# A data-driven recurrence as one loop instead of three nested ones, with its weights fetched before the branches

### Which function is being tuned?

```python
x = x + _L0_conv_ref(_ln_c(x), ...)                       # attention over pixels
t = _to_tokens(x)
t = t + _L0_ffn_ref(_ln_t(t), ...)                        # recurrence over 33 steps
x = _from_tokens(t, x)
x = x + _L1_conv_ref(_ln_c(x), ...)                       # deformable 3x3 convolution
t = _to_tokens(x)
x = _from_tokens(t + _L1_ffn_ref(_ln_t(t), ...), x)       # mixture of experts

def step(h, p):                                           # inside _L0_ffn_ref
    op = jnp.argmax(h[0, 0, :NOPS])                       # 19 operations
    y = attention(h, p['wq'][op], p['wk'][op], p['wv'][op]) @ p['wo'][op]
    h = jnp.where(p['am'][op], y, h)
    z = jax.nn.relu(h @ p['w1'][op] + p['b1'][op]) @ p['w2'][op] + p['b2'][op]
    h = jnp.where(p['fm'][op], z, h)
    return (h, None)
```

### What was edited?

- The nest becomes one loop of 17 iterations over two steps. Its stride is a register: 1 while the recurrence lives and 18 once the code is NONE (256), so that the loop is left at its next test. The guards by `live` go.
- On SP, the three ffn weight transfers move into `fetch`, right behind the registers and ahead of all branches, with the index limited to the last row. At NONE they are issued too, from a row that isn't used, and SP waits for them.
- A new tile `xs` holds x + u. It is made once before the loop (`summed`, two operations on x and u in SBUF), and in each ffn step from the result in PSUM ahead of u (two 128x256 operations). The sum behind the loop goes, and the later residual reads xs.
- The clearing of semaphores and the two clear signals move on DVE from the end of a step to `begin`, the start of the next one, behind a wait for both halves of xs.
- The last normalization stands behind the loop on PE and DVE instead of in `finish`.
- Fewer fillers: 14 short ones instead of 18 ahead of the loop, 1 long one instead of 3 behind each step, none of the FILL kind, and 2 long ones instead of 4 behind the normalization.

```diff
-NEST = (3, 3, 2)
-assert 2 * NEST[0] * NEST[1] * NEST[2] >= STEPS
-NONE = 4 * STEPS
+ROUNDS = (STEPS + 1) // 2
+NONE = 256
+assert NONE >= 4 * STEPS
...
-FILL = (0, 1)
-LONG = 3
+LONG = 1
...
+        xs = sb("xs", [P, F])
...
+            def fetch(p):
...
                 if body.loads:
                     eng.reg_mul(wi, cur, OPS)
                     eng.reg_add(wi, wi, op)
+                    eng.reg_alu(wi, wi, STEPS * OPS - 1, ALU.min)
+                    body.load(eng, wi, p)
+                    with eng.If_cmp(code, NONE, "IS_GE"):
+                        body.finish(eng, p)
                 eng.reg_add(cur, cur, 1)
 
             eng.reg_mov(cur, 0)
-            eng.reg_mov(live, 1)
-            fetch()
-            with eng.Fori(0, NEST[0]), eng.If_cmp(live, 1, "IS_EQ"), \
-                    eng.Fori(0, NEST[1]), eng.If_cmp(live, 1, "IS_EQ"), eng.Fori(0, NEST[2]):
+            eng.reg_mov(stride, 1)
+            fetch(0)
+            with eng.Fori(0, ROUNDS, stride):
                 for p in range(2):
-                    with eng.If_cmp(live, 1, "IS_EQ"):
-                        with eng.If_cmp(code, NONE, "IS_LT"):
-                            body.begin(eng)
-                            eng.reg_alu(has_ffn, code, 1, ALU.bitwise_and)
-                            eng.reg_alu(has_att, code, 2, ALU.bitwise_and)
-                            with eng.If_cmp(has_att, 0, "IS_NE"):
-                                body.attention(eng, wi, p)
-                            with eng.If_cmp(has_ffn, 0, "IS_NE"):
-                                body.ffn(eng, wi, p, fetch)
-                            with eng.If_cmp(has_ffn, 0, "IS_EQ"):
-                                body.no_ffn(eng, p, fetch)
-                        with eng.If_cmp(code, NONE, "IS_GE"):
-                            body.finish(eng)
-                            eng.reg_mov(live, 0)
+                    with eng.If_cmp(code, NONE, "IS_LT"):
+                        body.begin(eng, p)
+                        eng.reg_alu(has_ffn, code, 1, ALU.bitwise_and)
+                        eng.reg_alu(has_att, code, 2, ALU.bitwise_and)
+                        with eng.If_cmp(has_att, 0, "IS_NE"):
+                            body.attention(eng, wi, p)
+                        with eng.If_cmp(has_ffn, 0, "IS_NE"):
+                            body.ffn(eng, p, fetch)
+                        with eng.If_cmp(has_ffn, 0, "IS_EQ"):
+                            body.no_ffn(eng, p, fetch)
+
+                eng.reg_alu(stride, code, 8, ALU.logical_shift_right)
+                eng.reg_mul(stride, stride, ROUNDS)
+                eng.reg_add(stride, stride, 1)
...
+            def load(self, sp, wi, p):
                 i = sp.snap(wi, min_val=0, max_val=STEPS * OPS - 1)
                 step = lambda name: dr("L0_ffn_ffn_" + name)[bass.ds(i, 1)]
                 sp.dma_start(w1[:, p, :], every_pair(step("w1").rearrange("o c d -> (o c) d"))).then_inc(
                 sp.dma_start(w2b1[:, p, :], step("w2b1").rearrange("o c d -> (o c) d")).then_inc(sem("l_w2_%d" % p), 16)
...
+            def finish(self, sp, p):
+                for name in ("w1", "w2", "b2"):
+                    sp.wait_ge(sem("l_%s_%d" % (name, p)), 16)
...
-            def ffn(self, pe, wi, p, fetch):
-                keep_clock(FILL[p], 7)
+            def ffn(self, pe, p, fetch):
...
                 last.then_inc(sem("l_ffn"), 1)
                 keep_long(LONG, 7)
-                fetch()
+                fetch(1 - p)
...
-            def finish(self, pe):
-                norm_pe(pe, 3, lambda j: (sem("b_x"), j + 1), 0)
-                keep_long(LONG + 1, 5)
...
+            def begin(self, dve, p):
+                dve.wait_ge(sem("l_xs"), J)
+                dve.sem_clear(loop_sems)
+                dve.sem_clear(load_sems[1 - p])
+                dve.sem_inc(sem("clear_pe"), 1)
+                dve.sem_inc(sem("clear_act"), 1)
...
                 dve.wait_ge(sem("l_b2_%d" % p), 16)
                 dve.wait_ge(sem("l_ffn"), 1)
+                for j in range(J):
+                    half = slice(j * N, j * N + N)
+                    nc.vector.scalar_tensor_tensor(out=xs[:, half], in0=ps[:, 4, half], scalar=b2[:, p:p + 1],
+                                                   in1=x[:, half], op0=ALU.add, op1=ALU.add).then_inc(sem("l_xs"), 1)
                 nc.vector.tensor_scalar(u[:, :], ps[:, 4, :], b2[:, p:p + 1], None, ALU.add).then_inc(sem("l_h"), 1)
                 dve.wait_ge(sem("l_h"), 1)
-                self.end(dve, p)
+                dve.wait_ge(sem("l_done"), 1)
 
             def no_ffn(self, dve, p, fetch):
                 self.pick(dve)
-                fetch()
-                self.end(dve, p)
+                fetch(1 - p)
+                summed()
+                for name in ("w1", "w2", "b2"):
+                    dve.wait_ge(sem("l_%s_%d" % (name, p)), 16)
+                dve.wait_ge(sem("l_done"), 1)
...
-            def end(self, dve, p):
-                dve.wait_ge(sem("l_done"), 1)
-                dve.sem_clear(loop_sems)
-                dve.sem_clear(load_sems[p])
-                dve.sem_inc(sem("clear_pe"), 1)
-                dve.sem_inc(sem("clear_act"), 1)
-
-            def finish(self, dve):
-                for j in range(J):
-                    half = slice(j * N, j * N + N)
-                    nc.vector.tensor_tensor(x[:, half], x[:, half], u[:, half], ALU.add).then_inc(sem("b_x"), 1)
-                dve.wait_ge(sem("zero_x"), 5)
-                for j in range(J):
-                    centered, scale = norm_dve(dve, 3, j)
-                    nc.vector.scalar_tensor_tensor(out=xwin[:, j, XTOP:XTOP + H, :],
-                                                   in0=centered.rearrange("p (r c) -> p r c", r=H), scalar=0.0,
-                                                   in1=scale.rearrange("p (r c) -> p r c", r=H),
-                                                   op0=ALU.max, op1=ALU.mult).then_inc(sem("c_u"), 1)
+        def summed():
+
+            for j in range(J):
+                half = slice(j * N, j * N + N)
+                nc.vector.tensor_tensor(xs[:, half], x[:, half], u[:, half], ALU.add).then_inc(sem("l_xs"), 1)
...
-            keep_warm(18, 7)
-            keep_long(LONG, 7)
+            keep_warm(14, 7)
+            keep_long(3, 7)
             recurrent(pe, PEBody())
+            norm_pe(pe, 3, lambda j: (sem("l_xs"), j + 1), 0, src=xs)
+            keep_long(2, 5)
...
-            dve.sem_inc(sem("clear_pe"), 1)
-            dve.sem_inc(sem("clear_act"), 1)
...
+            dve.wait_ge(sem("b_u"), 3)
+            summed()
             recurrent(dve, DVEBody())
+            dve.wait_ge(sem("zero_x"), 5)
+            for j in range(J):
+                centered, scale = norm_dve(dve, 3, j)
+                nc.vector.scalar_tensor_tensor(out=xwin[:, j, XTOP:XTOP + H, :],
+                                               in0=centered.rearrange("p (r c) -> p r c", r=H), scalar=0.0,
+                                               in1=scale.rearrange("p (r c) -> p r c", r=H),
+                                               op0=ALU.max, op1=ALU.mult).then_inc(sem("c_u"), 1)
...
-                nc.vector.scalar_tensor_tensor(out=x[:, half], in0=ps[:, 7, half], scalar=bn[:, 4:5], in1=x[:, half],
+                nc.vector.scalar_tensor_tensor(out=x[:, half], in0=ps[:, 7, half], scalar=bn[:, 4:5], in1=xs[:, half],
```

More of the change, by code:

```diff
@@ L498, in keep_warm, with norm_pe @@
                 nc.tensor.matmul(ps[0:C, bank, 0:2 * C], meanm[:, 0:C], cst[:, 0:2 * C], start=True, stop=True)
-        def norm_pe(pe, i, ready, fills, bank=5, between=None):
+        def norm_pe(pe, i, ready, fills, bank=5, between=None, src=x):
             for j in range(J):
@@ L505, in norm_pe @@
                 pe.wait_ge(*ready(j))
-                nc.tensor.matmul(ps[:, CBANK[j], 0:N], center, x[:, j * N:(j + 1) * N],
+                nc.tensor.matmul(ps[:, CBANK[j], 0:N], center, src[:, j * N:(j + 1) * N],
                                  start=True, stop=True).then_inc(sem("norm_c"), 1)
@@ L539, in recurrent @@
             wi = eng.alloc_register("wi")
-            live = eng.alloc_register("live")
+            stride = eng.alloc_register("stride")
             has_att = eng.alloc_register("has_att")
             has_ffn = eng.alloc_register("has_ffn")
-            def fetch():
+            def fetch(p):
                 body.start(eng)
@@ L673, in attention, with ffn @@
                 att_act(act, "r_", 0.0)
-            def ffn(self, act, wi, p, fetch):
+            def ffn(self, act, p, fetch):
                 act.wait_ge(sem("l_w2_%d" % p), 16)
@@ L683, in ffn @@
                 act.sem_inc(sem("l_done"), 1)
-                fetch()
+                fetch(1 - p)
             def no_ffn(self, act, p, fetch):
                 act.sem_inc(sem("l_done"), 1)
-                fetch()
-            def finish(self, act):
-                pass
```

(3 more changed lines are left out.)

30 lines of the change are left out of this document (13 added, 17 removed).

### What does the profiler show before the change?

The page is one execution under the profiler, slowest core; times in us unless marked ns, Lnnn a source line. Parts: engine busy times, 40 slices in busy tenths (PEclk is TensorE's granted clock), DMA queues, the critical chain, the costliest instruction groups (busy, mean ns, idle before and its releaser), DMA issues.

```text
span 135.6 us, 3195 instructions
## 1 busy us (share of the span) xinstructions
PE 121.6 (90%) x1230; PEld 87.7 (65%) x1231; DVE 72.7 (54%) x147; ACT 68.2 (50%) x121; POOL 24.6 (18%) x32
## 2 busy tenths in 40 slices
PE   6989789998989899999899869999999988989870
PEld 5556555667324325398798658988888977767640
DVE  0089985428452342206999669789594004336241
ACT  3253795278230404304994996978956631246000
POOL 8993000007500000000616005013000000000000
PEclk9999999999999999999999999999999999999999
DMA  4553000000101000000000000000000000000002
GB/s 123 136 78 88 1 0 5 0 0 10 29 0 29 3 7 2 0 5 0 0 0 5 0 0 5 0 5 0 5 2 0 5 2 5 0 0 0 0 0 87
DMA packets 2653, 2.16 MB, mean 16 GB/s; under 512 B 1290, under 2 KB 2346, under 8 KB 2632
## 3 DMA queue, kind: packets, MB, share of 16 engines
q0 software_dynamic: 464, 0.67, 2.6%
q1 hardware_dynamic: 1880, 0.78, 2.1%
q10 hardware_dynamic: 288, 0.42, 1.1%
HBM read 1.60 MB, written 0.26 MB: 14 GB/s over the span
## 4 chain that ended last, share of the span: by engine, by line
PE 58%; DVE 15%; ACT 10%; issue 6%; DMA 5%; SPq 3%; DVEq 0%; ACTq 0%
PE ps L962 9%; PE ps L486 7%; PE ps L493 7%; PE ps L976 4%; DVE smat L898 4%; PE ps L986 4%; PE ps L1275 3%; PE ps L874 3%; DMA bvrow<-in_L_conv_bv 3%; PE ps L286 2%; ACT tx L833 2%; DMA w<-in_L_ffn_ffn_w 2%; PE ps L510 2%; PE ps L636 2%; DVE smatT L719 2%
## 5 line engine op out<-in xcount | busy, mean ns | idle before, releaser
L898 DVE TENSOR_TENSOR smat<-ty,tx 128x1536 f32<-128x1536 f32 (+1 forms) x14 | 21.5, 1555 | 5.2 <-ACT tx L833 5.1
L939 ACT ACTIVATE smatT<-ps 128x1536 f32<-128x1536 f32 x12 | 17.4, 1452 | 8.8 <-PE ps L962 8.6
L962 PE MATMUL ps<-cst,smat 128*128 128x128 f32 x144 | 18.0, 274 | 1.7 <-DVE smat L898 1.4
L962 PEld LDWEIGHTS ps<-cst,smat 128*128 128x128 f32 x144 | 15.8, 140 | 3.0 <-DVE smat L898 2.8
L486 PE MATMUL ps<-cst 128*128 128x256 f32 x62 | 16.0, 384 | 0.0
L486 PEld LDWEIGHTS ps<-cst 128*128 128x128 f32 x62 | 11.0, 190 | 2.0 <-issue 0.7
L493 PE MATMUL ps<-cst 128*128 128x512 f32 x26 | 12.1, 604 | 0.0
L986 PE MATMUL ps<-samp,wc 128*128 128x128 f32 x72 | 11.0, 291 | 0.0
L976 PE MATMUL ps<-smatT,xt 128*32 128x96 f32 x384 | 10.4, 249 | 0.5 <-ACT samp L930 0.4
L986 PEld LDWEIGHTS ps<-samp,wc 128*128 128x128 f32 x72 | 8.9, 190 | 1.6
L976 PEld LDWEIGHTS ps<-smatT,xt 128*32 128x32 f32 x384 | 7.9, 109 | 2.6 <-issue 1.8
(11 more groups left out here) (195 smaller groups left out, 193.7 us busy)
## 6 DMA issues: line engine op xcount, KB each, us to landing
cst<-in_cst ACTq DMA_DIRECT2D x1, 278.0 KB, 4.0
x<-in_x SPq DMA_DIRECT2D x2, 128.0 KB, 3.3
ew<-in_L_ffn_weight POOLq DMA_DIRECT2D x4, 64.0 KB, 2.3
ew<-in_L_ffn_weight POOLq DMA_DIRECT2D x1, 256.0 KB, 4.2
out<-fin SPq DMA_DIRECT2D x2, 128.0 KB, 2.3
cst<-in_cst ACTq DMA_DIRECT2D x1, 129.0 KB, 3.1
w<-in_L_ffn_ffn_w SPq DMA_DIRECT2D x2, 64.0 KB
a<-in_L_conv_w SPq DMA_DIRECT2D x1, 64.0 KB
```

The lines of the kernel that those rows point to most:

```text
L898: return nc.vector.tensor_tensor(smat[:, n % 3, BP * part.start:BP * part.stop, :].rearrange("p u (g r c) -> p (u g) r c", g=DG, c=W), ty[ ...
L939: nc.scalar.activation(smatT[:, n % 2, :, :, :].rearrange("p k g n -> p (k g n)"), ps[:, bank:bank + 3, :].rearrange("p b n -> p (b n)"), ...
L962: last = nc.tensor.transpose(ps[:, bank + u // BP, (u % BP) * P:(u % BP + 1) * P], smat[:, n % 3, u, :], ident)
```

### What were the times without the change?

| what | value |
|---|---|
| median of 3 runs | 137.3 us (136.98 to 137.52) |
| the profiled execution's own time | 137.45 us |
| its span (first to last instruction) | 135.6 us |
| PE, DVE, ACT, POOL busy | 121.6, 72.7, 68.2, 24.6 us |
| stretch of the change, from the last half of u to the convolution | about 31.2 to 57.8 us of the span |

### Faster or slower?

The edit saved 1.1% of the run time.

The kernel after takes 135.95 us (median of 20 executions, 135.17 to 138.11); the kernel before, measured beside it, 137.3 us (20 executions, 136.88 to 137.82). The ratio is 0.989, with a 95% interval of 0.9875 to 0.9909: faster by 1.1%, inside the forecast's range and 0.25 us from its figure.

The account below looks back on a forecast made before the run. PE was taken as held at four places by data, its own fillers or sequencers in branches. Terms +1.4 + 0.15 - 1.45 - 1.8 = -1.7 us from 137.45 gave 135.75, forecast as 135.7; own range 135.1 to 136.4, overall 134.4 to 137.2.

Parts of the forecast that it names:

- the four terms: Changes at first step, between steps, into normalization and into convolution: +1.4, +0.15, -1.45 and -1.8 us.
- 36 or sooner: Sign of a wrong forecast: a first L638 near 36 or sooner, meaning the sums are not late; right was near 37.5.
- Start of the first step: PE's first step: two sums queue behind DVE's held ebcol copy, then clearing and signal, so it starts 1.4 us later.
- the bound of +0.5 for POOL's second clearing: Ahead of the first step: 0.5 us more if POOL's second clearing (35.22 to 35.86) holds the sums.
- its bound of -0.5: First step's term if the ebcol copy is not held in the new run: -0.5 us.
- The boundary between the steps: First to second step: two xs operations (0.80 us) and later clearing outweigh the earlier transfer, adding 0.15 us.
- It would be worth 1.0 if they were away: Between the steps: the earlier weight transfer, hidden by xs operations and later clearing, would gain 1.0 us without them.
- Into the normalization: Second step to L506: one long filler instead of three, x + u ready earlier, PE's loop exit short; -1.45 us.
- Into the convolution: L506 to L1275: with two fewer fillers and no nest, PE starts just behind xwin; -1.8 us.
- The fall of the clock: Rival: PE idles longer around the steps, clock drops to 1.2 GHz, streamed matmuls double; 139.4 us, chance 0.10.
- the weights decide after all: Rival: DVE's sums are not late, first step near 35.7, second nearer its transfer; 133.9 us, chance 0.08.
- A new wait eats the end: Rival: loop exit on PE or DVE costs what fillers cost, normalization 1.4 us later than forecast; 137.1 us, chance 0.13.

Follow-up runs that it names:

- e1: Kernel after, with the ffn weights issued behind SP's branches again, as before the change: 135.38 us, ratio 0.9892 to the kernel before.
- e4: Kernel after, with every filler as the kernel before has them: 138.74 us, ratio 1.0122 to the kernel before.
- e5: Kernel before (nest, late weights, x + u behind the last step), with the fewer fillers of the kernel after: 138.18 us, ratio 1.0001.
- e7: Kernel after, with x + u computed only when no step follows, plus one long filler between the steps: 132.68 us, ratio 0.9671 to the kernel before.
- e9: e7 with the weights issued behind the branches again: 133.39 us, ratio 0.9729 to the kernel before.
- e3: Kernel after, with one long filler added ahead of the first step and two ahead of the second: 135.53 us, ratio 0.9883 to the kernel before.
- e2: Kernel after, with DVE's copy of the small table ebcol moved behind the recurrence: 133.96 us, ratio 0.9744 to the kernel before.
- e6: Kernel after, with x + u computed only when the next code says no step follows, by a DVE branch: 133.45 us, ratio 0.9707 to the kernel before.
- e8: e2 with two long fillers at PE's begin in the second step: 133.77 us, ratio 0.9741 to the kernel before.
- e10: e7 with the copy of the small table moved behind the recurrence as well: 132.81 us, ratio 0.9679 to the kernel before.

### Why was the prediction right, by its steps?

The forecast of 135.7 us stands against 135.95, and its own range of 135.1 to 136.4 held. The mechanism was in the main the predicted one: the earlier transfer is hidden, DVE's clearing behind the sums sets both steps, and the gain lies ahead of the normalization and the convolution. e1 shows the first (ratio 0.9892 with the issue early or late), the brackets with L700 show the second, e4 and e5 the third. Part of the nearness of the number is luck. In the profile the four terms add up to -2.1 us where the forecast has -1.7: one was 0.74 too high, one 0.29 too low, and the sum missed by 0.4. The median is near the forecast all the same, since the profiled execution is the fastest of 20 and the median lies 0.78 us above it; the forecast had no term for that spread. The range, too, was narrower than its bounds: the bounds of the four terms add up to about 132.5 to 138.1, and the prediction does not say how 135.1 to 136.4 follows from them. Two of its signs speak against it in part: the first L638 came at 36.43, nearer to "36 or sooner" than to 37.5, and the granted clock was below 1 between 35 and 56 us.

*Start of the first step: +1.4 predicted, +0.66 measured.* The price of the sums was mis-sized. I had them start behind the end of the held copy, 0.76 us in all. They did not wait for it to end: they start at 31.96, 0.14 us behind the copy's start, and copy and sums end together at 34.95, 0.07 us behind POOL's clearing. From the end of the copy to L638 it is then 1.48 us, as the prediction's 0.05 + 0.3 + 1.1. So 0.76 of the 1.4 was not there, and the bound of +0.5 for POOL's second clearing was not needed either. What the prediction did have is that the copy is the cause: with it moved away, PE starts the step at 35.24 and the term is -0.45 (4.93 against 5.38), as its bound of -0.5 said.

*The boundary between the steps: +0.15 predicted, +0.20 measured.* The sum of 0.80 for the two `xs` operations is the row's (41.44 to u at 42.23) and is what e7 gets back (8.35 to 7.55). "It would be worth 1.0 if they were away" was too high for the early transfer: with them away e9 against e7 finds 0.19 at this boundary, since PE's own sequencer is next in line.

*Into the normalization: -1.45 predicted, -1.16 measured.* Two things that I had not in the sum cost time. The granted clock was at its lower level, 1.2 instead of 2.4 GHz, from 46 to 49.4 us, so the eight L651 matmuls took 3.34 us where the first step's took 2.77. With the clock held this stretch took 6.16 us (e3), -1.35, so the clock cost 0.19 here. And DVE starts the second step's third hidden part 0.38 us late (0.82 us of idle ahead of L721, 0.44 in the first step). This stands in e3 at full clock and with the same numbers, and in e4 and e9, but not in e1, e2, e6, e7, e8 or e10, where both steps show 0.44. The two make 0.57, more than the 0.29 missing; the rest came back at the exit, where L506 starts 0.78 us behind the first `xs` operation and I had 1.06. The rows of e8, first and second step:

```profile
38.58 0.75 DVE L722 TENSOR_SCALAR smatT<-ps,w2b 128x512 f32<-128x512 f32 x1 [0.44 <-DVE topi L762]
...
46.92 0.75 DVE L722 TENSOR_SCALAR smatT<-ps,w2b 128x512 f32<-128x512 f32 x1 [0.44 <-DVE topi L762]
```

In e8's trace DVE's sequencer has a hole of about the same length one instruction later, behind the issue of L722 (its next load, L547, starts at 47.3, and in the first step 0.04 us behind L722), where nobody waits for it. That it moves with the number of instructions ahead of it speaks for the fetch of instructions; no run tested that, and it stays open.

*Into the convolution: -1.8 predicted, -1.81 measured.* L1273 follows `xwin` at once (0.23 us of idle ahead of it, 0.15 behind the end of `xwin`). e4 and e5 show that it takes both the fewer fillers and the new loop.

*The rivals.* The fall of the clock, given 0.10, is in part what happens. Only 1 of 20 executions of the kernel after was at full clock; 12 more had 0.966 to 0.984, at 135.17 to 136.4 us, and seven had 0.942 to 0.957, 1.3 us and more above the median. I had priced it as a whole step at the lower level (+1.9) or none. In the profile it is less, 0.57 us at L651. But the profiled execution of e2, at a mean of 0.956, shows the whole step: the clock is down from 43.3 to 50.9 us, and from the second step to L506 it takes 7.72 us where e8, at full clock, takes 5.78. That is 1.94, the price in the prediction. None of the seven long executions of the kernel after was profiled; that they are of this kind is likely and not shown. My argument against it, that the clock stayed full through a late stretch with PE busy in pieces, was no argument: in the kernel after the like stretch (126 to 133 us) is granted 0.64. This late dent seems not to be the change's: in e6 and e8 it stands alone and makes a mean of 0.979, and 18 of the 35 executions of the kernel before in the experiments' rounds have such a mean (0.979 to 0.984). The rival "the weights decide after all" was priced at 133.9 under the condition that the sums are not late; e2 makes just that condition true and takes 133.96. The price came out and the name did not: in e2 PE goes from its fillers into the first step, and the second still waits for L700 (2.40 us of idle), not for the weights. "A new wait eats the end" did not come: nothing stands between `xwin` and L1273, though the 0.38 us hole is a small one of its kind.

### What carries over to other kernels?

Where a waiting engine is covered twice, by its own fillers and by its sequencer's walk through branches, taking away one cover is worth little (at the convolution 0.1 us lost with fewer fillers alone, 0.4 gained with the new loop alone, 1.8 with both), so such edits are timed as one. A value that only the last pass of a loop needs should be computed under that pass's branch: x + u in every step, with one held copy ahead of it, cost more (2.2%, the filler and the hole counted in) than the whole change brought (1.1%). Before a transfer is issued earlier, look at which bracket ends the wait for it and at how close the next in line is; an early issue is worth what the next in line leaves of it, 0 here with the sums in the way and something below 1 us without them. Fillers are taken out with the clock of every execution in view: the median hid what one filler in the right gap cures.

### What did the runs show of the hardware?

A DVE copy of 16x128 that was held by POOL's clearing for 3.13 us did not keep the next two DVE operations from starting (0.14 and 0.48 us behind its start), but it kept them from ending: all three end together. The same two sums without the copy take 0.76 us beside the same clearing.

The granted clock fell to its lower level at about 46.0 us in the kernel after, where PE had been idle for 2.4 us (42.38 to 44.77), and in the kernel before with few fillers behind 1.97 us of idle (its profile has 0.57 for 44 to 52 us). By the mean clock it is the common case: 0.942 to 0.969 in 18 of 20 executions of the kernel after, where the kernel before has 0.979 or more in all 35 listed. With 1.59 us of idle (e6) the profile keeps the full clock there, and three of six executions have 0.970 or less. With two long fillers in that gap (e3) it was 0.98 or more in all six executions, at no cost in time.

A piece of 0.38 us in which DVE's sequencer issues nothing stands in the second step of the kernel after, e3, e4 and e9 ahead of the third `smatT` operation, and in e8 one instruction later. What makes it is not shown.
